# A first layer in split fp32r products: the last seven-product pair moved from 17 to 18, and the joins spread over one plain pair

## The edit

The order of the pairs becomes S P S P at the end instead of S S P P. The last S pair is run so that its q banks end one after another, q1 first; the joins take the banks in the order 2, 0, 3, 1, and each joined bank takes the products of the single plain pair left. The presets of h1 and h2 move from VectorE to ScalarE.

```diff
@@ -24,8 +24,7 @@
 
 
 
-KINDS = "PPPPSPPSPPSPSPSPSSPP"
-FINAL_PAIRS = 1
+KINDS = "PPPPSPPSPPSPSPSPSPSP"
 
 
 def columns(*sizes):
@@ -73,8 +72,10 @@
     EARLY = 2
     strassen = [p for p in range(pairs) if KINDS[p] == "S"]
     first_s, last_s = strassen[0], strassen[-1]
-    middle = last_s + 1
-    assert first_s == RAW_SLOTS and pairs - FINAL_PAIRS == middle + 1
+    final = last_s + 1
+    assert first_s == RAW_SLOTS and final == pairs - 1 and KINDS[last_s - 1] == "P"
+
+    BANKS = (2, 0, 3, 1)
     part_slots, taken = [], 0
     for kind in KINDS:
         need = 2 if kind == "S" else 1
@@ -118,9 +119,11 @@
         x_act = sb("x_act", [P, 4, batch], F32)
         h1_act = sb("h1_act", [P, P], F32)
         h2_act = sb("h2_act", [P, P], F32)
+        q1_copy_tile = sb("q1_copy", [P, batch], F32)
+        q1_copy = q1_copy_tile[:, :]
         y = sb("y", [quarters, P], F32)
 
-        q1_copy, v_sum, u_sum, c21_part, c22_part = (sums[:, n * batch:(n + 1) * batch] for n in range(5))
+        v_sum, u_sum, c21_part, c22_part = (sums[:, n * batch:(n + 1) * batch] for n in range(4))
 
 
         x_acc = [psum(f"x_acc{b}", [P, batch]) for b in range(4)]
@@ -149,7 +152,8 @@
         sums_lo = sem("sums_lo")
         sums_made = sem("sums_made")
         pairs_used = sem("pairs_used")
-        middle_used = sem("middle_used")
+        last_plain_used = sem("last_plain_used")
+        last_sums_used = sem("last_sums_used")
         q1_copied = sem("q1_copied")
         joined_sums = sem("joined_sums")
         x_joined = sem("x_joined")
@@ -247,8 +251,14 @@
                     act.wait_ge(sums_made, made + 5)
                     act.activation(hi[summed][:, D2.stop:D4.stop], sums[:, D2.stop:D4.stop], ACT.Copy).then_inc(sums_hi, 1)
 
-            act.wait_ge(pairs_used, last_s + 1)
+            act.wait_ge(last_plain_used, 1)
             act.activation(q1_copy, q1[:, :], ACT.Copy).then_inc(q1_copied, 1)
+
+            act.wait_ge(biases_loaded, 48)
+            act.wait_ge(q1_copied, 1)
+            act.activation(h1_acc[:, 0:P], zeros, ACT.Identity, bias=h1_bias[:, :]).then_inc(h1_preset, 1)
+            act.wait_ge(joined_sums, 2)
+            act.activation(h2_acc[:, 0:P], zeros, ACT.Identity, bias=h2_bias[:, :]).then_inc(h2_preset, 1)
 
         @block.vector
         def _(dve):
@@ -329,31 +339,34 @@
                                       ALU.subtract).then_inc(sums_lo, 1)
 
 
+
             def join(b, part):
-                dve.wait_ge(middle_used, b + 1)
                 dve.scalar_tensor_tensor(x_acc[b][:, :], part, par[:, B_IN_AT + b % 2:B_IN_AT + b % 2 + 1],
                                          x_acc[b][:, :], ALU.add, ALU.add).then_inc(x_joined, 1)
 
             dve.wait_ge(params_loaded, 16)
-            dve.wait_ge(pairs_used, last_s + 1)
+            dve.wait_ge(last_plain_used, 1)
             dve.wait_ge(q1_copied, 1)
+            join(2, q1_copy)
+            dve.wait_ge(sums_lo, len(strassen))
+            dve.wait_ge(last_sums_used, 1)
             dve.tensor_tensor(v_sum, q6[:, :], q1_copy, ALU.subtract).then_inc(joined_sums, 1)
+            dve.wait_ge(last_sums_used, 2)
             dve.wait_ge(joined_sums, 1)
             dve.tensor_tensor(u_sum, q5[:, :], v_sum, ALU.add).then_inc(joined_sums, 1)
+            dve.wait_ge(last_sums_used, 3)
             dve.tensor_tensor(c21_part, q7[:, :], v_sum, ALU.subtract).then_inc(joined_sums, 1)
+            dve.wait_ge(pairs_used, last_s + 1)
             dve.wait_ge(joined_sums, 2)
             join(0, u_sum)
+            dve.wait_ge(joined_sums, 3)
+            join(3, c21_part)
             dve.tensor_tensor(c22_part, u_sum, q7[:, :], ALU.subtract).then_inc(joined_sums, 1)
             dve.wait_ge(joined_sums, 4)
             join(1, c22_part)
-            join(2, q1_copy)
-            join(3, c21_part)
-
-            dve.wait_ge(biases_loaded, 48)
-            dve.tensor_scalar(h1_acc[:, 0:P], zeros, h1_bias[:, :], None, ALU.add).then_inc(h1_preset, 1)
-            dve.tensor_scalar(h2_acc[:, 0:P], zeros, h2_bias[:, :], None, ALU.add).then_inc(h2_preset, 1)
-            for b in range(4):
-                dve.wait_ge(x_summed, b + 1)
+
+            for n, b in enumerate(BANKS):
+                dve.wait_ge(x_summed, n + 1)
                 for q in range(2):
                     cols = slice(q * batch // 2, (q + 1) * batch // 2)
                     dve.tensor_scalar(x_act[:, b, cols], x_acc[b][:, cols], 0.0, 1.0, ALU.max, ALU.min).then_inc(x_ready, 1)
@@ -382,7 +395,7 @@
                 for b in WHITE_BLOCKS:
                     product(b, hi, lo, p, t)
                 for b in WHITE_BLOCKS + BLACK_BLOCKS:
-                    product(b, lo, hi, p, t)
+                    product(b, lo, hi, p, t, stop=(stop and b == 1))
                 for b in BLACK_BLOCKS:
                     last = product(b, hi, lo, p, t)
                 return last
@@ -413,12 +426,14 @@
                     return pe.matmul(bank[:, :], w_part[w_slot][:, w], x_part[x_slot][:, x], start=start, stop=stop,
                                      skip_group_check=True)
 
-                def five(w_part, x_part, starts=False, stops=False):
-                    seven(q6, w_part, SB, x_part, D2, summed, summed, starts, stops)
-                    seven(q5, w_part, SA, x_part, D1, summed, summed, starts, stops)
-                    seven(q7, w_part, SC, x_part, D3, summed, summed, starts, stops)
-                    seven(c21, w_part, A22, x_part, D4, plain, summed)
-                    return seven(c12, w_part, SD, x_part, B22, summed, plain)
+
+                of_sums = ((q6, SB, D2, summed, summed), (q5, SA, D1, summed, summed), (q7, SC, D3, summed, summed),
+                           (c21, A22, D4, plain, summed), (c12, SD, B22, summed, plain))
+
+                def five(w_part, x_part, starts=False):
+                    for bank, w, x, w_slot, x_slot in of_sums:
+                        end = seven(bank, w_part, w, x_part, x, w_slot, x_slot, start=(starts and bank in (q5, q6, q7)))
+                    return end
 
                 k = strassen.index(p)
                 if first:
@@ -432,12 +447,21 @@
                 seven(q1, hi, A11, lo, B11, plain, plain)
                 seven(c11, hi, A12, lo, B21, plain, plain)
                 seven(q1, lo, A11, hi, B11, plain, plain, stop=last)
-                seven(c11, lo, A12, hi, B21, plain, plain)
+                end = seven(c11, lo, A12, hi, B21, plain, plain, stop=last)
+                if last:
+                    end.then_inc(last_plain_used, 1)
                 pe.wait_ge(sums_hi, 2 * k + 2)
                 five(hi, hi, starts=first)
                 pe.wait_ge(sums_lo, k + 1)
-                five(hi, lo)
-                end = five(lo, hi, stops=last)
+                if not last:
+                    five(hi, lo)
+                    return five(lo, hi)
+
+                for bank, w, x, w_slot, x_slot in of_sums:
+                    seven(bank, hi, w, lo, x, w_slot, x_slot)
+                    end = seven(bank, lo, w, hi, x, w_slot, x_slot, stop=True)
+                    if bank in (q5, q6, q7):
+                        end.then_inc(last_sums_used, 1)
                 return end
 
             for n in range(WARM_UP_MATMULS):
@@ -466,48 +490,40 @@
             early_tile(1, 0)
             early_tile(1, 1).then_inc(pairs_used, 1)
 
-            for p in range(EARLY, middle):
+            for p in range(EARLY, final):
                 if KINDS[p] == "P":
                     tile(p, 0)
-                    tile(p, 1).then_inc(pairs_used, 1)
+                    tile(p, 1, stop=(p == last_s - 1)).then_inc(pairs_used, 1)
                 else:
                     strassen_pair(p).then_inc(pairs_used, 1)
 
 
-            pe.wait_ge(hi_ready, tiles_split(middle, TC - 1))
-            for b in range(4):
+            pe.wait_ge(hi_ready, tiles_split(final, TC - 1))
+            for n, b in enumerate(BANKS):
+                pe.wait_ge(x_joined, n + 1)
                 for t in range(TC):
-                    product(b, hi, hi, middle, t)
-                if b == 0:
-                    pe.wait_ge(lo_ready, tiles_split(middle, TC - 1))
+                    product(b, hi, hi, final, t)
+                if n == 0:
+                    pe.wait_ge(lo_ready, tiles_split(final, TC - 1))
                 for t in range(TC):
-                    product(b, hi, lo, middle, t)
-                    end = product(b, lo, hi, middle, t, stop=(t == TC - 1))
-                end.then_inc(middle_used, 1)
-
-            def h1_products(b):
+                    product(b, hi, lo, final, t)
+                    end = product(b, lo, hi, final, t, stop=(t == TC - 1))
+                end.then_inc(x_summed, 1)
+
+            def h1_products(n):
+                b = BANKS[n]
                 for q in range(2):
-                    pe.wait_ge(x_ready, 2 * b + q + 1)
+                    pe.wait_ge(x_ready, 2 * n + q + 1)
```

(16 more changed lines are left out.)

## The program it belongs to

```python
out1 = white_features @ w_in.T + b_in          # [512, 5120] @ [5120, 256]
out2 = black_features @ w_in.T + b_in
x = clip(concatenate([out1, out2], axis=1), 0, 1)   # [512, 512]
x = clip(x @ w_h1.T + b_h1, 0, 1)              # w_h1: [32, 512]
x = clip(x @ w_h2.T + b_h2, 0, 1)              # w_h2: [32, 32]
return x @ w_out.T + b_out                     # w_out: [1, 32]
```

## Where the time went without the edit

| | us |
|---|---|
| median of 3 runs | 116.89 (116.87 to 117.56) |
| profiled execution, its own time | 117.36 |
| its span in the profile | 115.6 |
| PE busy | 111.1 (96%) |
| PEld busy | 90.5 (78%) |
| DVE busy | 103.8 (90%) |
| ACT busy | 63.3 (55%) |

### Profiler output for the unedited kernel

The page is one execution under the profiler, slowest core; times in us unless marked ns, Lnnn a source line. Parts: engine busy times, 40 slices in busy tenths (PEclk is TensorE's granted clock), DMA queues, the critical chain, the costliest instruction groups (busy, mean ns, idle before and its releaser), DMA issues.

```text
span 115.6 us, 1341 instructions
## 1 busy us (share of the span) xinstructions
PE 111.1 (96%) x531; PEld 90.5 (78%) x531; DVE 103.8 (90%) x103; ACT 63.3 (55%) x62; POOL 0.2 (0%) x4
## 2 busy tenths in 40 slices
PE   7899999999999999999999999999999999999981
PEld 7767888888888888888888888888888886886850
DVE  0549898999999999999999999999999999999942
ACT  4449873599923996069609931991390599200000
POOL 0000000000000000000000000000000000000000
PEclk9999999999999999999999999999999999999999
DMA  3999999999789595895948576675960000000000
GB/s 66 402 358 411 425 420 422 432 418 429 294 273 422 223 333 165 340 418 167 397 102 354 135 319 181 281 227 227 280 221 0 0 0 0 0 0 6 0 0 1
DMA packets 4342, 26.44 MB, mean 229 GB/s; under 512 B 748, under 2 KB 1008, under 8 KB 2416
## 3 DMA queue, kind: packets, MB, share of 16 engines
q1 hardware_dynamic: 4192, 26.22, 59.7%
q10 hardware_dynamic: 144, 0.13, 0.6%
HBM read 26.35 MB, written 0.00 MB: 228 GB/s over the span
## 4 chain that ended last, share of the span: by engine, by line
DVE 51%; DMA 20%; PE 14%; issue 9%; SPq 3%; ACT 1%; DVEq 0%
DVE lo L256 23%; DMA raw<-features 20%; DVE lo L328 11%; PE x_acc L374 10%; DVE sums L308 6%; DVE sums L312 4%; DVE sums L316 4%; SPq L180 3%; DVE sums L305 2%; PE q L413 1%; PE q L492 1%; ACT hi L210 1%; PE x_acc L413 1%; SPq L177 1%; PE q L514 0%
## 5 line engine op out<-in xcount | busy, mean ns | idle before, releaser
L256 DVE TENSOR_TENSOR lo<-raw,hi 128x2560 fp32r<-128x2560 f32 (+6 forms) x38 | 53.3, 1435 | 2.6 <-ACT hi L210 2.3
L210 ACT ACTIVATE hi<-raw 128x1280 fp32r<-128x1280 f32 (+5 forms) x45 | 43.8, 1033 | 7.1 <-DMA raw<-features 6.9
L374 PE MATMUL x_acc<-lo,hi 128*128 128x512 f32 x104 | 33.4, 390 | 0.0
L374 PE MATMUL x_acc<-hi 128*128 128x512 f32 (+1 forms) x106 | 29.8, 389 | 0.6 <-ACT hi L210 0.3
L374 PE MATMUL x_acc<-hi,lo 128*128 128x512 f32 x104 | 30.1, 390 | 0.0
L374 PEld LDWEIGHTS x_acc<-hi 128*128 128x128 f32 x106 | 19.5, 188 | 5.6 <-ACT hi L210 0.8
L246 ACT ACTIVATE hi<-sums 128x1280 fp32r<-128x1280 f32 x7 | 8.9, 1277 | 26.3 <-DVE sums L312 26.3
L374 PEld LDWEIGHTS x_acc<-lo,hi 128*128 128x128 f32 x104 | 19.4, 188 | 4.3 <-DVE lo L256 0.4
L374 PEld LDWEIGHTS x_acc<-hi,lo 128*128 128x128 f32 x104 | 19.5, 188 | 4.0
L328 DVE TENSOR_TENSOR lo<-sums,hi 128x2560 fp32r<-128x2560 f32 x7 | 19.7, 2819 | 0.2 <-ACT hi L248 0.2
L413 PE MATMUL q<-lo,hi 128*128 128x512 f32 x28 | 8.7, 393 | 0.3 <-DVE lo L328 0.3
(11 more groups left out here) (35 smaller groups left out, 47.6 us busy)
## 6 DMA issues: line engine op xcount, KB each, us to landing
raw<-features SPq DMA_DIRECT2D x15, 1280.0 KB, 5.6
raw<-features SPq DMA_DIRECT2D x9, 640.0 KB, 9.8
raw<-features SPq DMA_DIRECT2D x2, 256.0 KB, 3.5
par<-params SPq DMA_DIRECT2D x1, 131.0 KB, 5.6
raw<-features ACTq DMA_DIRECT2D x1, 128.0 KB, 3.2
h_bias<-bias_rows SPq DMA_DIRECT2D x2, 0.5 KB
y_bias<-bias_rows SPq DMA_DIRECT2D x1, 0.0 KB
out<-y SPq DMA_DIRECT2D x1, 2.0 KB
```

Of the source, the lines that this page charges most:

```text
L210: act.activation(hi[s][:, cols], raw[r][:, cols], ACT.Copy).then_inc(signal, 1)
L256: dve.tensor_tensor(lo[s][:, cols], raw[r][:, cols], hi[s][:, cols].bitcast(F32), ALU.subtract).then_inc(signal, n)
L374: return pe.matmul(x_acc[b][:, cols], w_part[s][:, at(t, slice(half * P, (half + 1) * P))], x_part[s][:, at(t, x_cols)], start=start, stop ...
```

## Measured

Run time went down by 0.56%.

| | before | after |
|---|---|---|
| median of 11 runs | 116.87 us | 116.27 us |
| ratio, 95% interval | | 0.9944 [0.9924, 0.9964] |
| profiled execution, its own time | 117.36 us | 116.51 us |
| its span | 115.6 us | 114.7 us |
| PE busy | 111.1 us | 110.1 us |

The kernel is 0.6 us faster. The two profiled executions lie 0.85 us apart, more than the medians, since the one of before was 0.49 us over its median and the one of after 0.24 us; times are therefore compared by medians and ratios, and traces are used for what waited for what.

The account below looks back on a forecast made before the run. TensorE was taken to bound the kernel, VectorE close behind. Without the 0.55 us remainder wait, but with 0.2 to 0.3 us at a join, the last pair ends at 110.0, not 110.60: 0.6 us saved, 116.3 us, range 115.7 to 117.0.

Parts of the forecast that it names:

- The wait of 0.55 us: TensorE's second adjacent seven-product pair, 5.31 us against 4.76, waiting for VectorE's last remainder; the reordering was to remove this 0.55 us.
- A wait of 0.2 to 0.3 us at the second bank: In the last pair, TensorE finishes the first bank's six products at 105.4 and waits for join 0, ending at 105.6.
- The last pair takes 5.71 us behind its join: TensorE's last pair, from 104.05 + 0.25, takes 5.71 us and ends at 110.0, where it was 110.60.
- slow start: Last pair on TensorE: 5.71 us where a plain pair takes 5.46 us; kept in the forecast as 0.25 us.
- five operations of 0.69 us: VectorE, free of remainders at 102.16, runs join 2, three sums and join 0, ending at 105.6.
- The strongest way to slower: Copy of q1 and waits between the sums delay the join chain by 1.3 us; last pair ends 111.3, time 117.6 us.
- the late join: Before the change, the first join came late, so TensorE's last pair began 0.29 us late, at 104.89 instead of 104.60.

## Afterwards

### Why the time was right, and the account of the gain was not

**The main cause.** Before the change the kernel's end is set at join 0, the first point at which TensorE needs the combined seven-product sums. TensorE may pass it when VectorE has run the sums v, u and c21 and join 0, and these start at the later of two moments: VectorE's last remainder, and the end of q6 on TensorE. Before the change VectorE's work set it: with 0.91 us of products taken off TensorE just ahead of the join, the ratio was 1.0007, and TensorE waited 1.18 us for the join instead of 0.29 us. The change gains since six products (bank 2, joined first) run ahead of join 0, so 18 products, 4.38 us, are left behind it and no longer 24 products, 5.71 us; join 0 releases TensorE 0.49 us later by the traces (105.38 against 104.89). That is 0.84 us, of which 0.15 us is a lead that VectorE happened to have in the second trace; the medians are 0.6 us apart. After the change join 0 and TensorE's own products are nearly level: with join 0 moved ahead of the sum c21 no wait was left, and the median stayed at 116.30 us.

**The parts pay in full only together.** Bank and join order alone gave 0.3 us (116.56 us, ratio 0.9972); TensorE's wait for the remainder, 0.45 us there, then lay open on the path. The new pair order with banks and joins in the old order was slower than before (117.38 us, ratio 1.0058): the last seven-product pair now ends one plain pair nearer to the join, VectorE idled 0.59 us for q6, and TensorE 1.37 us for join 0. With both, but the products of the last seven-product pair in the old order, the kernel took 117.07 us, ratio 1.0023: q6 was complete four products later, and VectorE idled 0.62 us for it. All three gave 116.27 us, ratio 0.9944. The fourth part, the presets on ScalarE, was not tried alone; the traces show it off the path, as the clip of the last bank still waits for TensorE in both kernels (0.60 us before, 0.45 us after), and from the end of the last pair to the end of the span it is 5.0 us before and 4.9 us after.

**The forecast of 116.3 us** was met by 116.27 us. Point by point:

- *The wait of 0.55 us for the last seven-product pair's remainder goes away.* It did: that pair takes 4.76 us after the change and took 5.31 us before. But the forecast took the saving from this wait and named the joins with less work in front of them only as a cost. This is the step that failed. Before the change that wait hid under the wait for join 0, as the run with four products less shows, and with the new pair order and the old bank order it came back as idle time at the join. It is worth something only once the bank order has put work in front of join 0.
- *A wait of 0.2 to 0.3 us at the second bank.* It was 0.49 us in the trace. TensorE reached it 0.5 us sooner than summed (104.89 for 105.4) and join 0 came 0.26 us sooner (105.34 for 105.6), so half of TensorE's lead turned into waiting. The lead is a difference between executions: the seven-product pair 16, up to which both kernels run the same products, began at 89.07 in the trace of before, at 88.56 in that of the change, and at 88.30 to 88.85 in the six others. The last pair ended at 109.76, forecast 110.0. That 116.3 us fits to 0.03 us is in part luck.
- *The last pair takes 5.71 us behind its join, 0.25 us more than a plain pair of 5.46 us.* Most of that difference is in how the chain of waits counts: it takes 5.71 us from the start of the first product to the end of the last, and 5.46 us from end to end. From the first start to the last start it is 5.33 us (104.89 to 110.22) against 5.23 us (99.14 to 104.37), so the slow start is worth 0.1 us.
- *VectorE runs five operations of 0.69 us as soon as it is free.* They took 101.93 to 105.34, 3.41 us, forecast 3.45. The forecast left out the condition: q6 must be complete. It was, at about 102, because the last pair's products now run bank by bank; with the old product order v started at 103.02. This part of the change, which the forecast did not price, is worth 0.44 us by the traces and about 0.9 us by the ratios; against an execution of the changed kernel with a short wait at the join it would be about 0.7 us, by an estimate.
- *The strongest way to slower, a join chain delayed by waits ahead of the sums.* Both kernels in which the sum v had to wait for q6 were slower than the change, 117.38 us and 117.07 us, where the forecast put such a case at 117.6. It named the copy of q1 and the waits between the sums as the cause, though; what delayed the sums was q6.
- *If the late join and the slow start vanish too, about 115.7 us.* With join 0 moved ahead of the sum c21 the wait vanished from the trace, and the median was 116.30 us all the same. The wait of 0.49 us is that of one execution; with the starts seen in two other traces it would be 0.1 to 0.15 us, by an estimate, so little was left to gain.

Of the ways to read the profile, the Trainium skill ("Perfetto Trace Analysis", Optimization Strategy) says to find the gaps on the engine in question and what releases each, and then to make that dependency start or complete sooner. The trace of before has two such gaps ahead of the last products, 0.55 and 0.29 us. Moving the seven-product pair closed the larger one, and with nothing done about the join behind it the kernel was 0.58% slower.

What stays open: how long the wait at bank 0 is in most executions, as each kernel has one trace and the 0.1 to 0.15 us is an estimate; and how much the order of products is worth, as the intervals of the two ratios leave anything from about 0.4 to 1.4 us.

### What to carry to other kernels

Before a gap on the busiest engine is counted as a gain, look for the next point where that engine waits for another one: if that wait is nearly due already, the gap only moves there. Here taking 0.91 us off TensorE ahead of such a point gave no gain by the ratio, while reordering so that six products run ahead of it gave 0.3 us. When two engines are level (96% and 90% busy), move the work that needs nothing from the other engine in front of the hand-over, and let the results that the hand-over needs be complete first. Before a wait in a trace is counted as time to be won, look whether other executions have it.

### What the runs showed of the hardware

- Instructions that are the same in both kernels came up to 0.95 us apart in two executions: the last seven-product remainder of the old pair order started at 93.87 in the trace of the kernel before and at 92.92 in that of the same kernel with four products less further on. The lead builds up where the first transfers land. The remainder of the second tile, behind a transfer, started at 7.90 in the first and at 7.03 in the second; the lead fell to 0.46 us by 13 us (13.16 and 12.70), and grew again where VectorE waited 0.29 us for a transfer in the first alone; from 22 us on the two timelines stay 0.94 to 0.95 us apart, as VectorE is hardly idle any more. The timelines of VectorE in the two executions, one fence for each:

```profile
7.90 1.56 DVE L256 TENSOR_TENSOR lo<-raw,hi 128x768 fp32r<-128x768 f32 x2 [1.68 <-ACT hi L210]
...
19.69 0.69 DVE L299 TENSOR_TENSOR sums<-raw 128x512 f32<-128x512 f32 x1 [0.29 <-DMA raw<-features]
...
22.33 0.82 DVE L312 TENSOR_TENSOR sums<-sums,raw 128x640 f32<-128x640 f32 x1
...
93.87 2.82 DVE L328 TENSOR_TENSOR lo<-sums,hi 128x2560 fp32r<-128x2560 f32 x1
```

```profile
7.03 1.56 DVE L256 TENSOR_TENSOR lo<-raw,hi 128x768 fp32r<-128x768 f32 x2 [1.06 <-ACT hi L210]
...
21.39 0.82 DVE L312 TENSOR_TENSOR sums<-sums,raw 128x640 f32<-128x640 f32 x1
...
92.92 2.82 DVE L328 TENSOR_TENSOR lo<-sums,hi 128x2560 fp32r<-128x2560 f32 x1
```

- From the first start to the last, the last pair's 24 products took 5.21 us with the new bank order alone (104.31 to 109.52), where they followed others without a wait, and 5.31 to 5.36 us in the four kernels with the old bank order, where they began after a wait for join 0. A wait of TensorE thus cost 0.10 to 0.15 us beyond its own length. Whether it is the restart or the joins that run beside the products wasn't tried.
- A product of 512 fp32r columns starts every 0.227 us at the full granted clock. The Trainium skill ("TensorE: Matmul & The Clock Gate", Phases on the wall clock) puts the back-to-back gap of 512 columns at about 216 ns; this kernel, where every product also loads new weights, is 5% above it, and the measurement decides.
